# Edge lists, step tables and the h, q, k and v tiles of a two-layer graph network in one stage, X loaded first, tile loops unrolled

## The diff under test

Both stages become one, front_phase, with one block. ScalarE issues the four loads of X at once. The statistics of the first 12 tiles are taken first and their norm factors computed (`shares[0]`); the other 37 tiles' statistics are taken five per tile between the first nine tiles of h. VectorE's list work goes in between tiles 9 to 13, the transposes of the lists on TensorE between tiles 13 to 25 (their PSUM banks are now 6 and 7), the copies of them into the table at tiles 14 to 26, and the table of steps at tiles 40 to 44. The stores of dst_pad, flag_tab and meta_tab and the load of the table's last row are issued by GpSimd and no longer by SyncE. The loops over tiles are unrolled Python loops on every engine; before, 46 of the 49 tiles were run by a hardware loop of two tiles per turn. The weights are loaded first on SyncE's queue. SBUF addresses of the lists move behind those of q and the weights. The arithmetic is the same.

The new stage, cut (the old code is shown above; `shares`, `share_norms` and `share_scales` are the old norm computation on a range of tiles):

```diff
+    shares = [slice(0, PER), slice(PER, NT)]
+    LISTS_AT = 9
+    META_AT = 14
+    TABLES_AT = 40
     with ExitStack() as ctx:
...
         @block.sync
         def _(sp):
+
             for j, w in enumerate((T.Wq, T.Wk, T.Wv)):
                 sp.dma_start(wall[:, :, j * F:(j + 1) * F], w.rearrange("(k p) n -> p k n", p=P)).then_inc(w_in, 16)
+            sp.wait_ge(pads_set, 2)
+            for lst, tile in ((T.dst, dst_i), (T.src, src_i)):
+                sp.dma_start(tile[:, 0:NCH - 1, :], lst[0:(NCH - 1) * P * P].rearrange("(c p f) -> p c f", p=P, f=P)).then_inc(edges_in, 16)
+                sp.dma_start(tile[0:full_last, NCH - 1, :], lst[(NCH - 1) * P * P:full * P].rearrange("(p f) -> p f", f=P)).then_inc(edges_in, 16)
+                sp.dma_start(tile[full_last:full_last + 1, NCH - 1, 0:rest], lst[full * P:E].unsqueeze(0)).then_inc(edges_in, 16)
+            for t in range(NT):
                 sp.wait_ge(h_ready, t + 1)
+                sp.dma_start(T.h_tab[t * P:(t + 1) * P, :], hs[:, t % 2, :]).then_inc(h_out[t % 2], 16)
+                if t >= 2:
+                    store_kv(sp, t - 2)
+            store_kv(sp, NT - 2)
+            store_kv(sp, NT - 1)
             for stored in (h_out, kv_out):
                 sp.wait_ge(stored[0], 16 * (NT // 2 + 1))
                 sp.wait_ge(stored[1], 16 * (NT // 2))
 
...
         @block.gpsimd
         def _(pool):
+            nc.gpsimd.iota(c.iota[:, :], pattern=[[1, EG]], base=0, channel_multiplier=0,
+                           allow_small_or_imprecise_dtypes=True).then_inc(iotas, 1)
+            nc.gpsimd.iota(part[:, :], pattern=[[0, 1]], base=0, channel_multiplier=1,
+                           allow_small_or_imprecise_dtypes=True).then_inc(iotas, 1)
+            pool.wait_ge(shorts_set, 1)
+            pool.dma_start(T.dst_pad[0:(NCH - 1) * P * P].rearrange("(c p f) -> p c f", p=P, f=P), dst_s[:, 0:NCH - 1, :]).then_inc(padded_out, 16)
+            pool.dma_start(T.dst_pad[(NCH - 1) * P * P:NROW * P].rearrange("(p f) -> p f", f=P), dst_s[0:rows_last, NCH - 1, :]).then_inc(padded_out, 16)
+            pool.wait_ge(flags_set, 1)
+            pool.dma_start(T.flag_tab[0:(NCH - 1) * P, :].rearrange("(c p) f -> p c f", p=P), start[:, 0:NCH - 1, :]).then_inc(flags_out, 16)
+            pool.dma_start(T.flag_tab[(NCH - 1) * P:NROW, :], start[0:rows_last, NCH - 1, :]).then_inc(flags_out, 16)
+            pool.wait_ge(h_ready, PER)
+            nc.gpsimd.memset(c.acc[:, 0:PER * F], 0.0).then_inc(acc_clear, 1)
+            pool.wait_ge(meta_built, 3 * NCH)
+            pool.dma_start(T.meta_tab[:, :], meta[:, 0:NG, :].rearrange("p a b -> p (a b)")).then_inc(meta_out, 16)
+            pool.wait_ge(meta_out, 16)
+            pool.wait_ge(padded_out, 32)
+            pool.dma_start(last[:, :, :].rearrange("p a b -> p (a b)"), T.meta_tab[P - 1:P, :].broadcast_to([NT - 1, NG * 3 * G])).then_inc(last_in, 16)
+            pool.wait_ge(flags_out, 32)
+            for k in range(1, LOADS):
                 pool.wait_ge(h_ready, (k + 1) * PER)
                 nc.gpsimd.memset(c.acc[:, k * PER * F:(k + 1) * PER * F], 0.0).then_inc(acc_clear, 1)
             pool.wait_ge(h_ready, NT)
             nc.gpsimd.memset(c.acc[:, LOADS * PER * F:NTE * H * W], 0.0).then_inc(acc_clear, 1)
             pool.wait_ge(acc_clear, LOADS + 1)
 
...
+            def tile_stats(t):
+                v.wait_ge(c.x_in[t // PER], 16)
+                nc.vector.bn_stats(stats[:, t, :], X[:, t, :]).then_inc(normed, 1)
+
+            def share_norms(j):
+                ts = shares[j]
+                v.wait_ge(normed, ts.stop)
+                me, mo, se, so = (stats[:, ts, n] for n in (1, 4, 2, 5))
...
+                link(nc.vector.scalar_tensor_tensor(var[:, ts], var[:, ts], 1.0 / F, half[:, ts], ALU.mult, ALU.add))
+                nc.vector.tensor_scalar(var[:, ts], var[:, ts], EPS, None, ALU.add).then_inc(var_ready, 1)
+
+            def share_scales(j):
+                ts = shares[j]
+                v.wait_ge(std_ready, j + 1)
+                link(nc.vector.reciprocal(rstd[:, ts], std[:, ts]))
+                nc.vector.scalar_tensor_tensor(nmr[:, ts], mean[:, ts], -1.0, rstd[:, ts], ALU.mult, ALU.mult).then_inc(norm_ready, 1)
+
+            def lists(n):
+                if n == 0:
+                    v.wait_ge(edges_in, 6 * 16)
+                    nc.vector.tensor_copy(dst_s[:, :, :], dst_i[:, :, :]).then_inc(shorts_set, 1)
+                if n == 1:
+                    link(nc.vector.tensor_copy(dst_f[:, :, :], dst_i[:, :, :]))
+                if n == 2:
+                    link(nc.vector.tensor_copy(src_f[:, :, :], src_i[:, :, :]))
+                if n == 3:
+                    link(nc.vector.tensor_tensor(end[:, :, 0:P - 1], dst_f[:, :, 1:P], dst_f[:, :, 0:P - 1], ALU.not_equal))
+                if n == 4:
+                    nc.vector.tensor_scalar(start[:, :, 1:P], end[:, :, 0:P - 1], -BIG, None, ALU.mult).then_inc(flags_set, 1)
+
+            def build_meta(k):
+                v.wait_ge(transposed, k + 1)
+                rows = slice(k * P // G, (k + 1) * P // G)
+                bank = ps[:, 6 + k % 2, 0:3 * P].rearrange("p (w a t) -> p w a t", w=3, t=G)
+                nc.vector.tensor_copy(meta_i[:, rows, 0:G], bank[:, 0]).then_inc(meta_built, 1)
+                nc.vector.tensor_copy(meta[:, rows, G:2 * G], bank[:, 1]).then_inc(meta_built, 1)
+                nc.vector.tensor_copy(meta[:, rows, 2 * G:3 * G], bank[:, 2]).then_inc(meta_built, 1)
+
+            def tables(n):
+                if n == 0:
+                    v.wait_ge(last_in, 16)
+                    link(nc.vector.tensor_scalar(less[:, :], last[:, :, 2 * G - 1], limit[0:NT - 1, 0:1], None, ALU.is_lt))
+                    link(nc.vector.tensor_reduce(turn[0:NT - 1, :], less[:, :], AX, ALU.add))
+                    link(nc.vector.tensor_scalar(turn[0:NT - 1, :], turn[0:NT - 1, :], part[0:NT - 1, 0:1], 1.0, ALU.add, ALU.add))
+                    nc.vector.tensor_scalar(reach[:, :], c.iota[0:NT - 1, 0:NS], turn[0:NT - 1, 0:1], None, ALU.is_ge).then_inc(reached, 1)
+                if n == 2:
+                    v.wait_ge(nt_counted, 1)
+                    link(nc.vector.tensor_copy(nt_f[:, :], ps[:, 6, 0:NS]))
+                    link(nc.vector.tensor_scalar(c.win_base[:, :], nt_f[:, :], float(P), None, ALU.mult))
+                    link(nc.vector.memset(c.win_new[:, 0:1], 0.0))
+                if n == 3:
+                    link(nc.vector.tensor_tensor(c.win_new[:, 1:NS], nt_f[:, 1:NS], nt_f[:, 0:NS - 1], ALU.not_equal))
+                    link(nc.vector.tensor_scalar(c.win_new[:, 1:NS], c.win_new[:, 1:NS], -2.0 * BIG, None, ALU.mult))
+                    link(nc.vector.tensor_scalar(part[:, :], part[:, :], -1.0, None, ALU.mult))
+                    link(nc.vector.tensor_scalar(c.win_nodes[:, :], nt_f[:, :], -float(P), part[:, 0:1], ALU.mult, ALU.add))
+                if n == 4:
+                    link(nc.vector.tensor_copy(c.nt_row[0:1, 0:NS], nt_f[0:1, :]))
+                    link(nc.vector.tensor_tensor(ea_f[:, :], c.iota[0:1, 0:NS], nt_f[0:1, :], ALU.subtract))
+                    link(nc.vector.tensor_copy(c.ea_row[0:1, 0:NS], ea_f[:, :]))
+
+            def copy_hT(t):
+                v.wait_ge(hT_ps, t + 1)
+                wait(v, q_ps, t - 1)
+                wait(v, kv_ps, t - 1)
+                nc.vector.tensor_copy(hT[:, t % 2, :], ps[:, t % 2, 0:F]).then_inc(hT_ready, 1)
+
+            nc.vector.memset(X[:, NT - 1, :], 0.0).then_inc(tail_set, 1)
+            nc.vector.memset(dst_i[:, NCH - 1, :], PAD_DST).then_inc(pads_set, 1)
...
+            link(nc.vector.tensor_scalar(limit[:, :], part[:, :], 1.0, float(P), ALU.add, ALU.mult))
+            for t in range(PER):
+                tile_stats(t)
+            share_norms(0)
+            share_scales(0)
+            copy_hT(0)
+            for t in range(NT):
+                if t + 1 < NT:
+                    copy_hT(t + 1)
+                v.wait_ge(kv_ps, t + 1)
+                wait(v, kv_out[t % 2], 16 * (t // 2))
+                nc.vector.tensor_copy(kv[:, t % 2, :], ps[:, 4 + t % 2, :]).then_inc(kv_ready, 1)
+
+                if t < LISTS_AT:
+                    for n in range(PER + 5 * t, min(PER + 5 * (t + 1), NT)):
+                        tile_stats(n)
+                    if t == LISTS_AT - 2:
+                        share_norms(1)
+                    if t == LISTS_AT - 1:
+                        share_scales(1)
+                lists(t - LISTS_AT)
+                if META_AT <= t < META_AT + NCH:
+                    build_meta(t - META_AT)
+                tables(t - TABLES_AT)
+
...
         @block.scalar
         def _(act):
+            for k in range(LOADS):
+                act.dma_start(X[:, k * PER:(k + 1) * PER, :],
+                              T.x[k * PER * P:(k + 1) * PER * P, :].rearrange("(t p) f -> p t f", p=P)).then_inc(c.x_in[k], 16)
+            act.wait_ge(tail_set, 1)
```

(192 more changed lines are left out.)

37 lines of the change are left out of this document (15 added, 22 removed).

## What the kernel has to compute

```python
h = relu(layernorm(x))                       # no weights
q, k, v = h @ Wq, h @ Wk, h @ Wv             # 4 heads of 64
e = einsum('ehd,ehd->eh', k[src], q[dst]) / 16
a = softmax of e over the edges of each dst node
ft = segment_sum(v[src] * a, dst)
r = layernorm(ft + h, g, b)
x = x + layernorm(r + ffn(r), g, b)          # ffn: 256 -> 1024 -> 256
```

## Where the time went without the edit

| | before |
|---|---|
| median of 3 runs | 3424.26 us (3421.63 to 3424.63) |
| the profiled execution, its time | 3419.38 us |
| the profiled execution, its span | 3417.3 us |
| PE busy (matmul) | 3168.0 us, 93% |
| DVE busy | 2868.9 us, 84% |
| ACT busy | 2695.0 us, 79% |
| POOL busy | 1863.4 us, 55% |
| TensorE's granted clock, mean | 0.961 |

### Profiler output for the unedited kernel

How to read it: one execution, slowest core, us unless ns; L and a number is a source line. 1 busy time by engine, 2 the same in 40 slices (tenths; PEclk the granted TensorE clock), 3 DMA queues, 4 the chain that set the end, 5 groups by cost and what they waited for, 6 DMA issues and landing times. The chain is left out here.

```text
span 3417.3 us, 82119 instructions
## 1 busy us (share of the span) xinstructions
PE 3168.0 (93%) x18201; PEld 2612.5 (76%) x18202; DVE 2868.9 (84%) x9107; ACT 2695.0 (79%) x9968; POOL 1863.4 (55%) x1865
## 2 busy tenths in 40 slices
PE   4989999999999999999999999999999995899970
PEld 2658888888888888888888888888888874788860
DVE  5349899989999898998989899988999885789965
ACT  1349999988999899998989899988999883577750
POOL 0046666666666666666666666666666650500006
PEclk8989999999999999999999999999999997999985
DMA  6356666767666666767667676667666655711112
GB/s 192 139 164 202 203 206 203 201 197 203 203 204 206 186 205 201 206 200 205 200 200 205 198 205 202 205 199 202 200 203 206 197 171 133 114 47 47 45 34 76
DMA packets 365336, 599.33 MB, mean 175 GB/s; under 512 B 130218, under 2 KB 244648, under 8 KB 365128
## 3 DMA queue, kind: packets, MB, share of 16 engines
q0 software_dynamic: 144400, 467.07, 45.7%
q1 hardware_dynamic: 214588, 125.52, 14.3%
q10 hardware_dynamic: 6316, 6.40, 0.5%
HBM read 556.37 MB, written 42.42 MB: 175 GB/s over the span
## 5 line engine op out<-in xcount | busy, mean ns | idle before, releaser
L531 POOL DMA_INDIRECT arena<-kv_tab,arena x1756 | 1742.4, 992 | 869.2 <-issue 551.5
L637 ACT ACTIVATE arena<-arena 128x64 f32<-128x64 f32 x7024 | 1768.0, 335 | 0.0
L661 PE MATMUL psum<-arena 128*128 128x260 f32 x3512 | 1061.4, 411 | 0.0
L651 PE MATMUL psum<-arena 128*128 x3512 | 878.7, 393 | 10.5 <-ACT arena L620 10.5
L651 PEld LDWEIGHTS psum<-arena 128*128 128x128 f32 x3512 | 636.2, 191 | 86.5 <-issue 12.1
L552 DVE TENSOR_TENSOR arena<-arena,psum 128x1024 f32<-128x1024 f32 x439 | 536.1, 1221 | 127.2 <-DMA arena<-kv_tab,arena 118.2
L661 PEld LDWEIGHTS psum<-arena 128*128 128x128 f32 x3512 | 571.0, 192 | 67.3 <-issue 1.2
L592 DVE TENSOR_REDUCE arena<-arena 128x16 f32<-128x1024 f32 x439 | 532.0, 1212 | 0.0
L681 PEld LDWEIGHTS psum<-arena 128*128 128x128 f32 x3512 | 439.2, 192 | 103.5 <-DVE arena L588 78.7
L561 DVE SCALAR_TENSOR_TENSOR arena<-arena,psum 128x65 f32 x1756 | 483.9, 276 | 4.8 <-PE psum L661 4.6
L673 PEld LDWEIGHTS psum<-arena 128*128 128x128 f32 x3512 | 461.4, 192 | 31.1 <-DVE arena L547 1.4
(11 more groups left out here) (141 smaller groups left out, 2822.2 us busy)
## 6 DMA issues: line engine op xcount, KB each, us to landing
arena<-dst_pad SPq DMA_DIRECT2D x439, 128.0 KB
arena<-kv_tab,arena POOLq DMA_INDIRECT x1756
kv_tab<-arena SPq DMA_DIRECT2D x49, 256.0 KB, 2.0
arena<-meta_tab SPq DMA_DIRECT2D x439, 6.0 KB
arena<-flag_tab SPq DMA_DIRECT2D x439, 8.0 KB
xt_tab<-arena SPq DMA_DIRECT2D x1, 6370.0 KB, 26.1
xt_tab<-arena SPq DMA_DIRECT2D x49, 130.0 KB, 1.9
h_tab<-arena SPq DMA_DIRECT2D x49, 128.0 KB, 1.8
```

What stands on the lines that cost most here:

```text
L531: pool.indirect_dma_start(out=kv[:, u, g, :], out_offset=None, in_=T.kv_tab[:, :], in_offset=bass.IndirectOffsetOnAxis(ap=meta[:, u, g:g + ...
L637: m = nc.scalar.activation(pv[:, u, g, h, 0:D], kv[:, u, g, F + h * D:F + (h + 1) * D], ACT.Copy, scale=pv[:, u, g, h, D:W])
L651: m = nc.tensor.matmul(qe[u % 2][:, g, :], hot_w[:, u, g * P:(g + 1) * P], qw, start=True, stop=True)
L661: m = nc.tensor.matmul(sums[su % 2], hot_e[:, su, g, :], pv[:, su, g, :, :].rearrange("p h w -> p (h w)"), start=(g == 0), stop=(g == G - 1))
```

## Forecast, written ahead of the run

TensorE was taken to set the pace of the tiles, 2.8 us each. An earlier first h gains 41 us, less 8 on TensorE and 6 around the statistics: 27 us off, about 3397 us, range 3384 to 3409 us.

## Timing with the edit

New time over old: 0.9953, so close to no change.

| | before | after |
|---|---|---|
| median of 11 runs | 3423.47 us (3413.21 to 3430.27) | 3405.76 us (3402.15 to 3411.34) |
| ratio | | 0.9953, 95% interval 0.9942 to 0.9964 |
| span of the profiled execution | 3417.3 us | 3404.4 us |
| first h begins | 59.11 us | 24.75 us |
| last copy of kv begins | 200.22 us | 181.52 us |

The kernel is 17.7 us faster by the medians, and the new stage ends 18.7 us earlier. The rest of the span moved the other way in these two single executions, from 3217.1 to 3222.9 us; over all kernels of this study it lies between 3208 and 3223 us in no order, so this is spread of single executions.

The account below looks back on a forecast made before the run.

Parts of the forecast that it names:

- the first h at about 18 us: 41 us gained: Start of the kernel: first h needs only X's first quarter, twelve statistics and the norm chain; 18 us instead of 59.11.
- What comes back: Time the tiles lose to work moved under them: 8 us on TensorE and 6 us around VectorE's statistics.
- The transposes of the lists on TensorE, 7 us: Under the tiles: 39 list transposes go onto TensorE, which bounds the tiles, and should add 7 us.
- The statistics, the second norm chain and the first stores of h, 6 us: First nine tiles: five statistics each beside copies fill VectorE's 2.8 us; with norm chain and stores behind X, 6 us lost.
- The count of steps, 1 us: Under the tiles: the count of steps should add 1 us on TensorE.
- The edge stage starts from the same state, so its length stays: Edge stage: claimed its length does not change, because it starts from the same state.
- The way to slower, 0.9 us more a tile: Unrolled tiles and VectorE's chained steps stretch 49 tiles by 0.9 us, costing 44 us, about 3427 us; slower 0.02.

## Review

### Why the prediction was right, and which of its terms were not

The forecast was 3397 us with a range of 3384 to 3409; the kernel took 3405.76 us. Its side, its mechanism and the range held; the gain was put at 27 us and was 17.7. Below, "the first h" is the first of the 49 tiles of h, and the stage's end is the start of the last copy of kv, the tile of k and v that VectorE copies out of PSUM.

**The main cause of the gain: the first h no longer waits for the tables.** Before, the edge lists, the meta table's trip through memory and the table of steps all stood ahead of the first h at 59.11 us, with TensorE nearly idle. After, the first h starts at 24.75 us and the tables are made under the tiles; the stage ends 18.7 us earlier, and the kernel takes 17.7 us less. The order of loads alone is not the gain: with X loaded and its statistics taken first, but the two stages left apart, the kernel took 16.6 us more than before, since the tables' chain, still ahead of the first h, began 20.9 us later. Unrolling alone changed nothing that can be told (ratio 1.0004, 0.9993 to 1.0016).

**The step that failed: "the first h at about 18 us: 41 us gained".** It came at 24.75 us, 34.4 us gained. The terms I summed were right: the first quarter of X landed at 10.54 us (10 forecast), the twelve statistics took 4.0 us, and the variance was ready at 16.03 us. I left out that ScalarE, which must take the square root, also issues the loads of X, and that an issue holds its engine. It was busy with issuing until 22.70 us and took up the square root at 22.74. This was to be read in the trace before, where four loads of X already held ScalarE's queue for 11.55 us:

```profile
11.14 11.55 ACTq L188 DMA_DIRECT2D arena<-in_x  x4
```

There it cost nothing, as ScalarE had no other work until 56 us. With only the first quarter issued by ScalarE, and the rest by GpSimd once that had landed, the first h came at 16.77 us, 8.0 us sooner, and 5.3 us of that reached the end of the stage. The Trainium skill, page "DMA: Bandwidth & Descriptors", section "Issuing engines are not separate DMA queues", says of issuing from several engines that it "will only save the time on the sequencer it takes to initiate the DMA, which is usually small relative to the DMA itself". Here that time was 22 us for 6.4 MB, and the measurement decides.

**"What comes back", 14 us: the sum held (15.7 measured), most of its parts did not.**
- The transposes of the lists on TensorE, 7 us: thirteen tiles with three transposes took 3.13 us in place of 2.80, 4.3 us in all, as the engine that bounds the tiles has to run them. The 7 us came from a burst of transposes that stood alone; beside the matmuls of a tile three of them added only 0.33 us. TensorE also stood 1.8 us for the flags that VectorE was still making, which the forecast did not name, so the stretch lost 6.2 us in all, and that it comes near 7 is luck.
- The statistics, the second norm chain and the first stores of h, 6 us: 0.9 measured. Five statistics beside the two copies filled VectorE's 2.8 us but made TensorE wait in none of those tiles; it waited once, 0.45 us, after the second norm chain. I had charged for a risk that no row showed.
- The count of steps, 1 us: its matmul on TensorE cost 1.1, as forecast. VectorE's chained steps behind it cost 1.2 us more, with one cast at 1.73 us where it took 0.38 us before; the stretch lost 2.4.
- Not in the forecast at all: 6.2 us while the meta table's last row is read back into 48 partitions (880 KB, 9.1 us). The two stores of kv issued meanwhile took 8.7 us by their median and not 2.0, two buffers do not cover that, the copies of kv waited up to 6.67 us for a store, h waited 7.76 us for one of its own, and TensorE stood 4.31 us. Beside the larger write just before (2346 KB, 7.6 us) no tile was lost. With four buffers for h and kv this stretch ran at 2.80 us a tile and the stage ended 6.0 us sooner. The small sum of the errors is luck: 5.1 us too much for the statistics and 2.7 too much for the transposes met 6.2 us that were not thought of and some 3 us of waits for VectorE.

**"The edge stage starts from the same state, so its length stays": held** as far as single executions tell: what follows the last copy of kv took between 3208 and 3223 us in all kernels, without an order.

**The way to slower, 0.9 us more a tile: did not come.** The 49 tiles took 15.7 us more, 0.32 us each.

Both losses taken away at once (the first quarter of X alone from ScalarE and the rest held back, and four buffers), the kernel took 3387.21 us beside 3423.97 (ratio 0.9902, 0.9880 to 0.9924), with the first h at 16.69 us and the last copy of kv at 167.38, 14.1 us before the changed kernel's.

### What to carry to other kernels

When a serial prologue is moved under a stage that one engine fills, count its cost in that engine's time (here 0.33 us for three transposes) and look at each other engine only for whether it still fits. Then go through the queues: an engine that issues large loads is held while it does, so the first instruction of a critical chain must not stand behind them in its program; and large transfers beside small stores made those land later here, so that the buffers they free must be deep enough for that time, not for the mean. Look at which transfer the lost tiles stand beside: here it was not the largest one. To bring the first piece of data in early without holding an engine, hold the others back; issued from another engine at the same time, they slowed the first from 10.5 to 17.1 us.
